# A two-head graph layer: four of sixteen masked score tiles of each head in PSUM, two banks for transposes instead of three

## The edit

Of each head's 16 masked tiles, ACT writes the first four into a PSUM bank of that head's own and the other twelve into SBUF. DVE's first step of the maximum, one operation over eight tiles against eight, becomes two of four against four, one of them with its second operand in PSUM. To free the banks, the row of node numbers that the one-hot build reads moves into the bank of the weights, and PE's transposes get two banks instead of three. The build of the one-hot also waits for the weights of the unit before.

```diff
@@ heads_layer @@
-    HALF = Q // 2
     PAIRS = Q // 2
-    TURN_BANKS = 3
+    TURN_BANKS = 2
+    IN_PSUM = GROUP
+    HALVED = (Q - IN_PSUM) // 3
+    IOTA_AT = P
+    assert HALVED == IN_PSUM
...
-        masked = sb("masked", [P, heads, Q, NB])
-        top = sb("top", [P, HALF, NB])
+        masked = sb("masked", [P, heads, Q - IN_PSUM, NB])
+        top = sb("top", [P, 2 * HALVED, NB])
...
-        ps_edge, ps_acc, ps_out, ps_weights, ps_iota = (
-            ps("ps_edge"), ps("ps_acc"), ps("ps_out"), ps("ps_weights"), ps("ps_iota"))
+        ps_edge, ps_acc, ps_out, ps_weights = ps("ps_edge"), ps("ps_acc"), ps("ps_out"), ps("ps_weights")
+        ps_masked = [ps(f"ps_masked{k}")[:, 0:IN_PSUM * NB].rearrange("p (t n) -> p t n", n=NB) for k in range(heads)]
         weights = ps_weights[:, 0:Q * heads].rearrange("p (t k) -> p t k", k=heads)
-        iota = ps_iota[:, 0:NB]
+        iota = ps_weights[:, IOTA_AT:IOTA_AT + NB]
...
-                STEPS = 22
+                STEPS = 24
...
                 def head_max(n, hd, step):
                     ve.wait_ge(masked_made, heads * n + hd + 1)
-                    step(ve.tensor_tensor(top[:, :, :], masked[:, hd, 0:HALF, :], masked[:, hd, HALF:Q, :], ALU.max))
+                    low, middle_part, high = (slice(k * HALVED, (k + 1) * HALVED) for k in range(3))
+                    step(ve.tensor_tensor(top[:, 0:HALVED, :], masked[:, hd, low, :], ps_masked[hd], ALU.max))
+                    step(ve.tensor_tensor(top[:, HALVED:, :], masked[:, hd, middle_part, :], masked[:, hd, high, :],
+                                          ALU.max))
                     step(ve.tensor_reduce(column_max[:, hd, :], ...))
...
                         localize(i + (h == RING - 1), after(h))
+                        ve.wait_ge(weights_made, n + 1)
                         ve.wait_ge(aggregated, n + 1)
                         build_onehot(n + 1, after(h))
...
                         for hd in range(heads):
                             for t in range(Q):
-                                ins = ac.activation(masked[:, hd, t, :], mask[:, t, :], ACT.Identity,
+                                tile = ps_masked[hd][:, t, :] if t < IN_PSUM else masked[:, hd, t - IN_PSUM, :]
+                                ins = ac.activation(tile, mask[:, t, :], ACT.Identity,
                                                     bias=scores_sum[:, t, hd:hd + 1])
                             ins.then_inc(masked_made, 1)
```

## The program it belongs to

```python
def _L0_gnn_ref(atom, bond, W, attn_l, attn_r, bn_gamma, bn_beta, src, dst):
    H, D = attn_l.shape                                  # 2, 64
    h_edge = ((atom[src] + bond) @ W).reshape(-1, H, D)
    h_node = (atom @ W).reshape(-1, H, D)
    el = jnp.einsum('ehd,hd->eh', h_edge, attn_l)
    er = jnp.einsum('nhd,hd->nh', h_node, attn_r)
    s = el + er[dst]
    s = jnp.where(s > 0, s, NEG_SLOPE * s)
    smax = jax.ops.segment_max(s, dst, num_segments=N)   # maximum over a node's edges
    ex = jnp.exp(s - smax[dst])
    denom = jax.ops.segment_sum(ex, dst, num_segments=N)
    alpha = ex / denom[dst]
    ft = jax.ops.segment_sum(h_edge * alpha[..., None], dst, num_segments=N)
    ...                                                  # mean of heads, batch norm, relu

# in reference():
h = jnp.maximum(_layernorm(x, axis=-1), 0.0)
x = x + _L0_gnn_ref(h, edge_attr_64, ...)
h = jnp.maximum(_layernorm(x, axis=-1), 0.0)
x = x + _L1_gnn_ref(h, ...)                              # three plain layers
```

## Baseline

| what | before |
|---|---|
| median of 3 runs (lowest, highest) | 8979.29 us (8978.82, 8980.18) |
| the profiled execution: its time, its span | 8975.31 us, 8973.6 us |
| busy share of the span: PE, PEld, DVE, ACT, POOL | 55%, 49%, 75%, 50%, 72% |
| window 200 to 1200 us, all in the heads layer: busy PE, DVE, ACT, POOL | 730, 768, 714, 778 us |
| granted PE clock in that window (share of full speed) | 0.65 |
| ACT copies of transposed one-hot tiles (L1176), mean of one, all that wait | 582 ns; PE's edge transposes (L1273) 73.5 us in the window 200 to 2450 |
| ACT copy of transposed edge rows (L1184), idle before it in that window | 204.1 us, until PE's L1273 |
| PE's scores of pairs (L1284), idle before it in that window | 74.1 us, until ACT's L1184 |
| DVE maximum of two operands in SBUF, 128x1024 (L1081) | mean 1225 ns |
| DVE maximum of SBUF with PSUM, 128x512 (L1668, plain layers) | mean 687 ns |
| ACT tile of 128x128 into SBUF (L1241, heads) and into PSUM (L1759, plain), mean of one | 388 ns, 350 ns |

### Profiler output for the unedited kernel

One profiled execution on the slowest core, in us unless ns is written; L12 is line 12 of the kernel. 1 busy time (PEld: TensorE's weight loads), 2 busy tenths in 40 slices (PEclk: granted clock), 3 DMA queues, 4 the chain that ended last, 5 costly groups with the idle time before them and its releaser, 6 DMA issues. The chain is left out here.

```text
span 8973.6 us, 119229 instructions
## 1 busy us (share of the span) xinstructions
PE 4909.4 (55%) x23526; PEld 4403.1 (49%) x23526; DVE 6702.0 (75%) x11997; ACT 4443.3 (50%) x11726; POOL 6481.7 (72%) x6675
## 2 busy tenths in 40 slices
PE   4777777777745555555554555555554444444444
PEld 4666666666634444444444444444444444444444
DVE  5777777777757777777776777777776777777777
ACT  4777777777634444444443444444443444444443
POOL 4777777777527777777776777777776777777776
PEclk8666666666665555555555555555555555555555
DMA  2222222222212222222221222222221222222221
GB/s 81 52 53 54 54 53 53 52 52 52 45 58 32 32 32 32 32 32 32 32 30 29 32 32 32 32 32 32 32 32 28 35 35 35 35 35 35 35 35 32
DMA packets 576407, 351.60 MB, mean 39 GB/s; under 512 B 451755, under 2 KB 452651, under 8 KB 576237
## 3 DMA queue, kind: packets, MB, share of 16 engines
q0 software_dynamic: 212992, 229.61, 16.2%
q1 hardware_dynamic: 362519, 118.16, 5.6%
q10 hardware_dynamic: 850, 3.37, 0.1%
HBM read 322.82 MB, written 27.76 MB: 39 GB/s over the span
## 5 line engine op out<-in xcount | busy, mean ns | idle before, releaser
L1562 POOL DMA_INDIRECT plain_rows_in<-table,plain_idx x4992 | 4723.8, 946 | 1539.3 <-issue 1520.5
L1810 PE MATMUL plain_ps_sums<-plain_rows_in,plain_prob 128*128 x10080 | 2299.3, 413 | 0.3 <-ACT plain_prob L1768 0.3
L1810 PEld LDWEIGHTS plain_ps_sums<-plain_rows_in,plain_prob 128*128 128x128 f32 x10080 | 2234.0, 330 | 28.1 <-ACT plain_prob L1768 0.9
L1009 POOL DMA_INDIRECT heads_rows_in<-h_in,heads_idx x1664 | 1744.2, 1048 | 644.3 <-issue 524.7
L1768 ACT ACTIVATE plain_prob<-plain_prob 128x2048 f32<-128x2048 f32 x312 | 595.7, 1909 | 1967.1 <-DVE plain_prob L1694 1967.1
L1832 PE MATMUL plain_ps_max<-ident,plain_column_max 128*128 128x128 f32 x312 | 148.2, 475 | 1829.2 <-DVE plain_column_max L1674 1829.2
L1759 ACT ACTIVATE plain_ps_score<-plain_mask,plain_rows_in 128x128 f32<-128x128 f32 x3744 | 1110.8, 350 | 0.0
L1832 PEld LDWEIGHTS plain_ps_max<-ident,plain_column_max 128*128 128x128 f32 x312 | 56.8, 182 | 1921.0 <-DVE plain_column_max L1674 1921.0
L1241 ACT ACTIVATE heads_masked<-heads_mask,heads_scores_sum 128x128 f32<-128x128 bf16 x3328 | 982.3, 388 | 0.3
L1694 DVE TENSOR_TENSOR plain_prob<-plain_prob,plain_ps_max 128x2048 f32<-128x2048 f32 x312 | 713.7, 2287 | 267.7 <-PE plain_ps_max L1837 267.7
L1616 DVE SCALAR_TENSOR_TENSOR plain_mask<-plain_mask,plain_ps_er 128x2048 f32<-128x2048 f32 x315 | 720.4, 2287 | 193.8 <-PE plain_ps_er L1785 193.6
(11 more groups left out here) (248 smaller groups left out, 8513.4 us busy)
## 6 DMA issues: line engine op xcount, KB each, us to landing
plain_rows_in<-table,plain_idx POOLq DMA_INDIRECT x4992
heads_edges<-in_edge_attr SPq DMA_DIRECT2D x108, 512.0 KB
heads_rows_in<-h_in,heads_idx POOLq DMA_INDIRECT x1664
plain_own<-table SPq DMA_DIRECT2D x324, 33.5 KB, 2.3
table<-plain_out_sb SPq DMA_DIRECT2D x208, 33.5 KB
plain_unit_int<-unit_ints SPq DMA_DIRECT2D x324, 0.0 KB
plain_idx<-in_src SPq DMA_DIRECT2D x324, 8.0 KB
plain_dst_ids<-in_dst SPq DMA_DIRECT2D x324, 8.0 KB
```

The source lines that it names most:

```text
L1009: gp.indirect_dma_start(rows_in[h][:, t, :], None, table[:, :], bass.IndirectOffsetOnAxis(ap=idx[h][:, t:t + 1], axis=0)).then_inc(gathere ...
L1562: gp.indirect_dma_start(rows_in[h][:, t, :], None, table[:, :], bass.IndirectOffsetOnAxis(ap=idx[h][:, t:t + 1], axis=0)).then_inc(gathere ...
L1810: ins = te.matmul(sums[h % 2], prob[h % 2][:, t, :], rows, start=t == 0, stop=t == Q - 1)
```

## Measured

Slower: a run takes 0.90% more time than it did.

| | before | after |
|---|---|---|
| median, this comparison | 8979.06 us (8 runs, 8976.43 to 8981.66) | 9059.88 us (7 runs, 9058.57 to 9062.68) |
| ratio to before, 95% interval | | 1.0090 (1.0079 to 1.0102) |
| profiled execution: its time, its span | 8975.31 us, 8973.6 us | 9057.08 us, 9055.4 us |
| last start of the aggregating matmuls, the end of the heads layer | 2474.9 us | 2551.7 us |

The kernel is 80.8 us slower. In the two profiled executions 76.8 us of it have arisen when the heads layer ends.

A forecast was written before the change was run, and what follows sets the result against it. A loop between ACT and PE was taken to set each heads-layer unit. Refills of 73 us over 104 units, less 5 us for PSUM and some absorbed elsewhere, gave 66 us slower, 9045 us, range 9010 to 9085 us.

The forecast's parts named there:

- The cost of the refills: ACT's one-hot copies in the heads layer: waiting for PE with two banks adds about 0.7 us a unit, 73 us.
- The gain from PSUM: ACT's eight masked tiles a unit written into PSUM: at most 0.05 us saved a unit, 5 us in all.
- The room on DVE: DVE's wait before the expanded values, 0.72 us a unit: the 0.3 us added by the split maxima fit into it.
- absorbed elsewhere: Some of the added time was to vanish elsewhere in the kernel, no place named; 2 us in the sum.
- The length of a unit: Heads layer: one unit takes about 21.7 us, set by a loop between ACT and PE.
- The strongest way to the other side: ACT's eight PSUM tiles save 0.04 us each a unit, refills hidden: about 8946 us; chance of faster 0.05.

## Review

### Why the prediction was right, and what was off

**The cause.** With two banks for the one-hot transposes in place of three, ACT waits for PE's refill of the banks in the loop between the two that sets a unit's time. That is the main cause of the measured slowdown of 80.8 us: with the number of banks alone cut from three to two the kernel took 9055.1 us, 76.4 us more than before, and with the rest of the change but three banks it took 8978.1 us, the same as before (8978.7 us). The 4.4 us between 80.8 and 76.4 lie within the noise, as the two intervals overlap (ratios of 1.0079 to 1.0102 and 1.0069 to 1.0103). With two banks and the rest of the change, the heads layer ended within 0.2 us of where it ended with two banks alone. The prediction named this cause and said 66 us slower, 9045 us; the direction, the mechanism of the cost and the range (9010 to 9085 us) held, and the size came out 15 us low.

**The cost of the refills.** It was put at 0.6 us a unit where PE makes a group of four transposes in 0.66 us, at 0.6 to 1.1 us where it takes 1.12 us, and at 0.7 us on the mean. Measured is 0.71 us on the mean: the four copies take 2.91 us instead of 2.20. The two parts were less well sized than their mean, and that the mean fits is in part luck. At a granted clock of 1.00 the copies now take 2.40 us where they took 2.01, 0.4 us more and not 0.6, since PE makes two groups in one run of 1.14 us and not in twice 0.66 us. At 0.50 they take 3.24 us where they took 2.38, 0.86 us more, the middle of what was said. And the quick units have become fewer, which the prediction did not count: 44 of 100 had copies of at most 2.1 us before, 28 of 96 have copies of at most 2.5 us now. If their share had stayed at 44 of 100, the mean of the copies would be about 2.8 us, an estimate from the means of the two kinds (2.42 us and 3.11 us); so some 0.1 us of the 0.71 comes from this. The granted clock over 200 to 2440 us is 0.65 in both kernels. In 24 of the 96 units the refill of eight transposes had a mean granted clock between 0.52 and 0.81, neither the 0.50 nor the 1.00 of the others, and their copies took 2.59 to 3.19 us; part of such a refill ran at each. A refill of 1.14 to 1.97 us meets such a change more often than one of 0.66 to 1.12 us; that this is why the quick units are fewer is a reading, and no run tests it. The Trainium skill ("TensorE: Matmul & The Clock Gate", "What's actually happening") states that the engine's clock has two levels, 1.2 and 2.4 GHz; by that rule, the quickest and the slowest units are the two levels, and the trace agrees: eight transposes take 1.97 us at a granted clock of 0.50 and 1.14 us at 1.00.

**The gain from PSUM.** The prediction took off up to 0.05 us a unit, 5 us in all, for ACT's tiles in PSUM, though the two paces that it read, 0.295 us a tile into SBUF and 0.297 us into PSUM, give no saving. It is nothing: 9.35 us from the first masked tile to the first copy, before and after, and 0.293 us a tile into either memory. The Trainium skill ("ScalarE: Activation LUTs", "Step-by-step: what each stage is for") calls PSUM the lower-latency destination for ScalarE, useful only if TensorE doesn't need most of PSUM. The first half agrees in the duration of one tile, 355 ns against 388 ns, and gives no time here, as the next tile starts before the last has ended; the proviso is what happened, since the banks came from the transposes.

**The room on DVE.** It was expected that the longer maximum fits into DVE's wait of 0.72 us before the expanded values. The conclusion held and the place was wrong. Each maximum costs about 0.18 us more (two operations of 684 and 693 ns and 0.03 us between them, in place of 1225 ns), and with three banks it was taken from an earlier wait, that for PE's transposed maxima, which shrank from 1.28 to 1.00 us; the wait of 0.72 us kept 0.68. PE orders the transposes of the edge rows ahead of those of the maxima, so these wait for the same copies as the rest, and DVE's work ends in time. With two banks it was the same wait: 2.03 us a unit with the maximum in one operation, 1.68 us with the maximum in two.

**The terms that missed.** The sum was 73 us for the refills, less 5 us for the tiles in PSUM, less 2 us "absorbed elsewhere". Nothing was saved in PSUM, and nothing was absorbed: the unit grew by 0.74 us, the copies by 0.71 us. The heads layer ended 76.8 us later, 11 us more than the 66 us forecast; 7 us of these are the two terms taken off, and about 4 us are the refills and the stretch behind them. The remaining 4 us of the 80.8 lie outside the heads layer, in the layer between it and the plain ones: from the last aggregation to the first plain gather there are 141.0 us in the profile of before, 145.1 us in that of after, 143.0 us with two banks alone, 143.9 us with the rest of the change and three banks, and 145.0 us with four banks, which is faster. So these do not follow the number of banks. They are shorter in the two kernels in which the node numbers keep a bank of their own, and longer in the three in which they share the bank of the weights, with the added wait; but each is one execution, and the kernel with three banks and shared node numbers has the same median time as before (8978.1 us against 8978.7 us). Whether they belong to that move or to chance stays open. The heads layer alone ended 76.8 us later with the change, 76.6 us later with the two banks alone, 0.3 us earlier with the rest, and 21.9 us earlier with four banks.

**The length of a unit.** The prediction put a unit at about 21.7 us. The mean is 22.3 us, and the two units in the timeline that it went by start 22.2 us apart (1801.13 to 1823.31). Its sum did not use this number.

**The strongest way to the other side**, a saving of 38 ns a tile with the refills hidden (8946 us), fails in both halves: the saving isn't there, and the refills can't be hidden, as ACT copies the one-hot groups right after its masked tiles and PE can't refill a bank before.

### What to carry to other kernels

Before a PSUM bank is taken from a ring of buffers between two engines, count how many groups can be filled ahead while the reader is busy elsewhere. A group beyond that is refilled while the reader drains the others, and what the draining doesn't cover stands on the path, at the clock that the filler then has. Here the fourth bank was worth 18 us and the third 76 us, while the tiles put into the freed banks brought nothing, because ScalarE's pace was the same into either memory. The duration of one instruction (355 ns against 388 ns) said nothing of the gain; take the distance between the starts of two (0.293 us into either).

### What the runs showed of the hardware that was not expected

- The step from two to three banks isn't of one size: with three, the second and third copies cover most of one refill (a wait of 0.25 us in the slow units, none in the quick ones), with two, a wait of 0.72 us and one of 0.26 us stand in each slow unit.
- One run of eight transposes takes less than two runs of four: 1.14 us against twice 0.66 us at a granted clock of 1.00, and 1.97 us against twice 1.12 us at 0.50.
